# Attention and expert block on 8 cores: key weights loaded in whole rows, first normalisation moved first, two multiplications on VectorE, orders planned anew

## The edit

- The host's array `wqk` has 320 numbers in each row of each half: 64 of the keys' weights, and 256 in which the queries' weights of one head stand and the rest is zero. Before, the key weights were loaded as `wk_in` (64 numbers a row) and `wq_in` (the nonzero blocks alone); now each half `b` is loaded whole, in a load of its own.
- The product of both is made by two matmuls of 128 rows for each half, in place of eight of 32 rows. ScalarE copies both halves out of PSUM; before, ScalarE and VectorE took one part each.
- The load of the constants is issued ahead of the second load of x. VectorE normalises the first two tiles ahead of the other tiles' statistics.
- `normalise` of tiles 4 and 5 goes from GpSimd to VectorE; each tile has a semaphore of its own for it.
- The lists of all engines, the bank pairs in `TURNS` and `LAST_BANKS` are planned anew.

```diff
 TURNS = (
-    (KEY_W, 0, 0), (X_T, 0, 1), (X_T, 1, 2), (KEY, 0, 0), (X_T, 2, 1), (KEY, 1, 2), (SCORE, 0, 0), (KEY, 2, 1),
+    (X_T, 0, 0), (KEY, 0, 1), (X_T, 1, 2), (X_T, 2, 0), (KEY, 1, 2), (SCORE, 0, 1), (KEY, 2, 0), (SCORE, 1, 2),
...
-LAST_BANKS = (6, 2, 3, 4)
+LAST_BANKS = (6, 4, 5, 2)
...
-        A_BANKS = (0, 1, 6, 7)
+        A_BANKS = [ps[:, 6 + b, 0:HB * C].rearrange("p (r c) -> p r c", r=HB) for b in range(2)]
...
             sp.dma_start(x_all[:, 0:GP, :], x[:, 0:GP, :]).then_inc(x_loaded, 16)
+            sp.dma_start(const[:, :], consts).then_inc(const_loaded, 16)
             sp.dma_start(x_all[:, GP:TILES, :], x[:, GP:TILES, :]).then_inc(x_rest_loaded, 16)
-            sp.dma_start(const[:, :], consts).then_inc(const_loaded, 16)
...
             subtract_max(2)
+            subtract_max(3)
             normalise(1)
-            subtract_max(3)
+            subtract_max(4)
             normalise(2)
-            subtract_max(4)
             normalise(3)
             subtract_max(5)
             second_rstd(0)
-            normalise(4)
-            normalise(5)
...
-            act.dma_start(wk_in[:, :, :], wqk[:, :, 0:C]).then_inc(wk_loaded, 16)
-            act.dma_start(wq_in[:, :, :], own_blocks()).then_inc(wq_loaded, 16)
+            for b in range(2):
+                act.dma_start(wqk_in[:, b, :], wqk[:, b, :]).then_inc(wqk_loaded[b], 16)
...
             key_weights(0)
+            key_weights(1)
             z_evac(0)
...
             first_norm_stats(0)
             first_mean_variance(0)
+            first_normalised(0)
             first_norm_stats(1)
+            first_mean_variance(1)
             first_norm_stats(2)
-            first_mean_variance(1)
-            first_normalised(0)
-            key_weights(1)
+            bias_of_mask()
             first_mean_variance(2)
             first_normalised(1)
-            bias_of_mask()
...
             inverse(4)
-            second_normalised(0)
+            normalise(4)
             apply_gate(2)
             apply_gate(3)
+            second_normalised(0)
...
-            def key_weights():
-                take_turn(KEY_W, 0)
-                pe.wait_ge(wk_loaded, 16)
-                pe.wait_ge(wq_loaded, 16)
-                for b in range(2):
-                    for copy in range(2):
-                        for r in range(HB):
-                            rows = slice(CH * r, CH * r + CH)
-                            last = t_.matmul(ps[half(copy), A_BANKS[r], C * b:C * b + C], wk_in[rows, b, :], wq_in[rows, b, :], start=True, stop=True)
+            def key_weights(b):
+                pe.wait_ge(wqk_loaded[b], 16)
+                for copy in range(2):
+                    last = t_.matmul(ps[C * copy:C * copy + C, 6 + b, 0:HB * C], wqk_in[:, b, 0:C], wqk_in[:, b, C:], start=True, stop=True)
                 last.then_inc(a_done, 1)
...
             warm_up(4)
-            key_weights()
+            key_weights(0)
+            key_weights(1)
             x_transpose(0)
+            fill_keys(0)
             x_transpose(1)
-            fill_keys(0)
             x_transpose(2)
             fill_keys(1)
             scores(0)
```

More of the change, by code:

```diff
@@ L55 @@
 NCONST = K_FWG + E
-KEY_W, X_T, KEY, VAL, GATE, SCORE, PROB_T, X2_T, LOGIT, HIDDEN, B2 = (
-    "key_w", "x_t", "key", "val", "gate", "score", "prob_t", "x2_t", "logit", "hidden", "b2")
+X_T, KEY, VAL, GATE, SCORE, PROB_T, X2_T, LOGIT, HIDDEN, B2 = (
+    "x_t", "key", "val", "gate", "score", "prob_t", "x2_t", "logit", "hidden", "b2")
 TURNS = (
-    (KEY_W, 0, 0), (X_T, 0, 1), (X_T, 1, 2), (KEY, 0, 0), (X_T, 2, 1), (KEY, 1, 2), (SCORE, 0, 0), (KEY, 2, 1),
[L65 to L70, removed]
+    (X_T, 0, 0), (KEY, 0, 1), (X_T, 1, 2), (X_T, 2, 0), (KEY, 1, 2), (SCORE, 0, 1), (KEY, 2, 0), (SCORE, 1, 2),
+    (X_T, 3, 1), (SCORE, 2, 0), (VAL, 0, 2), (SCORE, 3, 1), (KEY, 3, 0), (GATE, 0, 2), (B2, 0, 1), (SCORE, 4, 0),
+    (PROB_T, 0, 2), (GATE, 1, 1), (SCORE, 5, 0), (PROB_T, 1, 2), (VAL, 1, 1), (GATE, 2, 0), (PROB_T, 2, 2),
+    (PROB_T, 3, 0), (VAL, 2, 2), (PROB_T, 4, 1), (X2_T, 0, 0), (HIDDEN, 0, 2), (LOGIT, 0, 1), (HIDDEN, 1, 0),
+    (HIDDEN, 2, 1), (PROB_T, 5, 2), (X2_T, 1, 0), (HIDDEN, 3, 2), (LOGIT, 1, 1), (HIDDEN, 4, 0), (HIDDEN, 5, 2),
+    (HIDDEN, 6, 1), (X2_T, 2, 0), (HIDDEN, 7, 2), (LOGIT, 2, 0), (HIDDEN, 8, 1), (HIDDEN, 9, 2), (HIDDEN, 10, 0),
+    (HIDDEN, 11, 1),
 )
@@ L93, in build @@
         b2_all = sb("b2_all", [P, 2, EP, C])
-        wk_in = sb("wk_in", [P, 2, C])
-        wq_in = sb("wq_in", [P, 2, C])
+        wqk_in = sb("wqk_in", [P, 2, C + HB * C])
         wgvo_in = sb("wgvo_in", [P, 2 * HC + 2 * C])
@@ L137, in build @@
         ps = ctx.enter_context(nc.psum_tensor("ps", [P, 8, BANK], F32))
-        A_BANKS = (0, 1, 6, 7)
+        A_BANKS = [ps[:, 6 + b, 0:HB * C].rearrange("p (r c) -> p r c", r=HB) for b in range(2)]
         x_loaded, x_rest_loaded, const_loaded, wgvo_loaded = (
             sem(n) for n in ("x_loaded", "x_rest_loaded", "const_loaded", "wgvo_loaded"))
-        wk_loaded, wq_loaded = sem("wk_loaded"), sem("wq_loaded")
+        wqk_loaded = [sem(f"wqk{b}_loaded") for b in range(2)]
         mask_loaded, w1_loaded, w2_loaded, stored = (sem(n) for n in ("mask_loaded", "w1_loaded", "w2_loaded", "stored"))
@@ L147, in build @@
         a_done = sem("a_done")
-        wkey_ready = [sem(f"wkey{n}_ready") for n in range(2)]
+        wkey_ready = [sem(f"wkey{b}_ready") for b in range(2)]
         small_ready, bias_ready = sem("small_ready"), sem("bias_ready")
@@ L161, in build @@
             sem(n) for n in ("score_done", "score_added", "max_done", "sub_done", "exp_done"))
-        sum_done, inv_ready, prob_ready, probT_done, probT_read = (
-            sem(n) for n in ("sum_done", "inv_ready", "prob_ready", "probT_done", "probT_read"))
+        sum_done, inv_ready, probT_done, probT_read = (
+            sem(n) for n in ("sum_done", "inv_ready", "probT_done", "probT_read"))
+        prob_ready = [sem(f"prob{p}_ready") for p in range(TILES)]
         att_done, gate_done, oproj_done, res_done = (sem(n) for n in ("att_done", "gate_done", "oproj_done", "res_done"))
@@ L221, in readers @@
                 return [(gelu_done, 2 * i + 2)]
-            if what == KEY_W:
-                return [(wkey_ready[0], 1)]
             if what == X_T:
@@ L227, in readers, with key_columns @@
                       LOGIT: lg_ready, B2: b2_ready}[what], i + 1)]
[L229 to L237, removed]
+        def key_columns(b):
+            return wkey[:, :].rearrange("p (r b c) -> p b r c", r=HB, b=2)[:, b]
         block = ctx.enter_context(nc.Block())
@@ L318, in normalise @@
                 pr = heads(prob[:, p, :])
-                g_.tensor_tensor(pr, pr, over_keys(row_inv[:, p, :]), ALU.mult).then_inc(prob_ready, 1)
+                g_.tensor_tensor(pr, pr, over_keys(row_inv[:, p, :]), ALU.mult).then_inc(prob_ready[p], 1)
             first_rstd(0)
@@ L346, in _ @@
             a_ = nc.scalar
-            act.dma_start(wk_in[:, :, :], wqk[:, :, 0:C]).then_inc(wk_loaded, 16)
-            act.dma_start(wq_in[:, :, :], own_blocks()).then_inc(wq_loaded, 16)
-            def key_weights(n):
-                act.wait_ge(a_done, 1)
-                a_.activation(key_columns(n), key_weights_ps(n), ACT.Copy, scale=score_scale).then_inc(wkey_ready[n], 1)
+            for b in range(2):
+                act.dma_start(wqk_in[:, b, :], wqk[:, b, :]).then_inc(wqk_loaded[b], 16)
+            def key_weights(b):
+                act.wait_ge(a_done, b + 1)
+                a_.activation(key_columns(b), A_BANKS[b], ACT.Copy, scale=score_scale).then_inc(wkey_ready[b], 1)
             def z_evac(n):
@@ L422, in _ @@
             exps(0)
+            val_evac(0, 1)
             val_evac(0, 0)
-            val_evac(0, 1)
             exps(1)
@@ L427, in _ @@
             key_evac(3, 1)
+            gate_tanh(0)
+            b2_evac()
+            exps(2)
             probT_evac(0)
-            exps(2)
-            gate_tanh(0)
             gate_tanh(1)
@@ L433, in _ @@
             probT_evac(1)
+            exps(4)
+            gate_tanh(2)
             val_evac(1, 0)
+            probT_evac(2)
             val_evac(1, 1)
-            exps(4)
-            probT_evac(2)
-            val_evac(2, 0)
             probT_evac(3)
@@ L441, in _ @@
             val_evac(2, 1)
-            b2_evac()
-            gate_tanh(2)
+            val_evac(2, 0)
+            probT_evac(4)
             load_gelu()
-            probT_evac(4)
             gelu(0)
             gelu(1)
-            choice_tanh(0)
             gelu(2)
             gelu(3)
+            probT_evac(5)
+            choice_tanh(0)
             gelu(4)
-            probT_evac(5)
             gelu(5)
@@ L457, in _ @@
             gelu(9)
+            choice_tanh(1)
             gelu(10)
             gelu(11)
-            choice_tanh(1)
             gelu(12)
@@ L498, in first_normalised, with key_weights @@
```

(107 more changed lines are left out.)

3 lines of the change are left out of this document (2 added, 1 removed).

## What the kernel has to compute

```python
def _L0_conv_ref(m, msa_mask, gamma, beta, Wq, Wk, Wv, Wg, bg, Wo, bo):
    x = (m - mu) * jax.lax.rsqrt(var + LN_EPS) * gamma + beta
    q = (x @ Wq).reshape(B, S, I, h, ch)
    k = (x @ Wk).reshape(B, S, I, h, ch)
    v = (x @ Wv).reshape(B, S, I, h, ch)
    gate = jax.nn.sigmoid(x @ Wg + bg).reshape(B, S, I, h, ch)
    a = jnp.einsum('bsihc,btihc->bihst', q, k) / np.float32(np.sqrt(ch))
    a = jax.nn.softmax(a + bias, axis=-1)
    o = (gate * jnp.einsum('bihst,btihc->bsihc', a, v)).reshape(B, S, I, h * ch)
    return o @ Wo + bo

def _L0_ffn_ref(x, Wg, bg, W1, b1, W2, b2):
    top_w, top_i = jax.lax.top_k(xf @ Wg + bg, TOP_K)
    w_dense = ...   # softmax of the two, at their places
    for e in range(E):
        h = jax.nn.gelu(xf @ W1[e] + b1[e], approximate=False)
        out = out + w_dense[:, e:e + 1] * (h @ W2[e] + b2[e])

x = x + _L0_conv_ref(_ln_c(x), ...)          # x is (1, 64, 96, 64)
t = t + _L0_ffn_ref(_ln_t(t), ...)
```

## The kernel as it stood

| | before |
|---|---|
| time, median of 3 | 61.69 us |
| profiled execution, its own time | 61.43 us |
| span of that execution, slowest core | 59.1 us |
| TensorE busy | 50.3 us (85%) |
| VectorE busy | 42.2 us (71%) |
| ScalarE busy | 39.1 us (66%) |
| GpSimd busy | 34.5 us (58%) |
| mean granted TensorE clock, cores | 0.971 to 1.000 |

### Its profile

The page is one execution under the profiler, slowest core; times in us unless marked ns, Lnnn a source line. Parts: engine busy times, 40 slices in busy tenths (PEclk is TensorE's granted clock), DMA queues, the critical chain, the costliest instruction groups (busy, mean ns, idle before and its releaser), DMA issues.

```text
span 59.1 us, 2760 instructions; the slowest of 8 cores (58.0 to 59.1 us)
## 1 busy us (share of the span) xinstructions
PE 50.3 (85%) x1144; PEld 39.3 (67%) x1144; DVE 42.2 (71%) x175; ACT 39.1 (66%) x90; POOL 34.5 (58%) x48
## 2 busy tenths in 40 slices
PE   3991569997954999899999999999999999899520
PEld 2630459765814687697886969799799769886510
DVE  1923485394999999958996385548976999895850
ACT  0340084409799999899999999398099559916400
POOL 5850542607379997985392079946039986995000
PEclk9999999999999999999999999999999999999997
DMA  0468600179000470000000000000000001020001
GB/s 0 126 94 160 232 0 0 22 222 438 39 0 0 80 272 14 6 11 0 6 11 0 0 11 0 0 11 0 0 11 0 0 11 40 5 50 11 0 16 29
DMA packets 2128, 2.85 MB, mean 48 GB/s; under 512 B 1092, under 2 KB 1732, under 8 KB 1988
## 3 DMA queue, kind: packets, MB, share of 16 engines
q1 hardware_dynamic: 1584, 2.54, 14.8%
q10 hardware_dynamic: 532, 0.13, 1.0%
HBM read 2.48 MB, written 0.20 MB: 45 GB/s over the span
## 4 chain that ended last, share of the span: by engine, by line
PE 58%; ACT 11%; DVE 11%; DMA 9%; issue 4%; POOL 2%; ACTq 2%; DVEq 0%
PE ps L966 15%; PE ps L958 14%; DMA wq_in<-in_wqk 9%; PE ps L842 6%; ACT hid L401 6%; PE ps L914 4%; PE ps L891 4%; PE ps L899 3%; PE ps L924 3%; ACT gate_t L380 3%; DVE row_sum L544 2%; DVE pick L609 2%; PE ps L880 2%; POOL prob L319 2%; PE ps L808 1%
## 5 line engine op out<-in xcount | busy, mean ns | idle before, releaser
L401 ACT ACTIVATE hid<-ps,const 128x256 f32<-128x256 f32 x48 | 18.4, 499 | 3.5 <-PE ps L958 3.5
L966 PE MATMUL ps<-w_sb,hid 128*64 128x64 f32 x384 | 12.8, 223 | 0.9 <-ACT hid L401 0.9
L966 PEld LDWEIGHTS ps<-w_sb,hid 128*64 128x64 f32 x384 | 11.9, 138 | 2.0 <-ACT hid L401 1.1
L958 PE MATMUL ps<-z,w_sb 64*64 64x256 f32 x192 | 11.7, 382 | 0.0
L297 POOL TENSOR_TENSOR b_parts<-b_all,wexp 128x512 f32<-128x512 f32 x6 | 6.2, 1050 | 6.2 <-issue 5.5
L958 PEld LDWEIGHTS ps<-z,w_sb 64*64 64x64 f32 x192 | 7.1, 133 | 2.2
L314 POOL TENSOR_TENSOR score<-score,row_max 128x512 f32<-128x512 f32 x6 | 6.3, 1042 | 3.2 <-DVE row_max L540 3.2
L319 POOL TENSOR_TENSOR prob<-prob,row_inv 128x512 f32<-128x512 f32 x6 | 6.3, 1043 | 2.4 <-DVE row_inv L548 1.7
L638 DVE SCALAR_TENSOR_TENSOR x_all<-ps,wexp,x_all 128x64 f32<-128x64 f32 x20 | 4.7, 278 | 1.6 <-PE ps L966 1.3
L842 PE MATMUL ps<-z_both,wkey 64*64 64x128 f32 (+1 forms) x64 | 5.3, 463 | 0.5 <-ACT z_both L361 0.5
L367 ACT ACTIVATE keys<-ps 128x512 f32<-128x512 f32 (+1 forms) x6 | 2.9, 524 | 3.4 <-PE ps L842 3.3
(11 more groups left out here) (78 smaller groups left out, 85.9 us busy)
## 6 DMA issues: line engine op xcount, KB each, us to landing
w_sb<-in_w SPq DMA_DIRECT2D x1, 1024.0 KB, 4.8
w_sb<-in_w SPq DMA_DIRECT2D x1, 512.0 KB, 4.1
wgvo_in<-in_wgvo SPq DMA_DIRECT2D x1, 320.0 KB, 4.8
mask_bias<-in_mask SPq DMA_DIRECT2D x1, 192.0 KB, 4.3
x_all<-in_x SPq DMA_DIRECT2D x1, 128.0 KB, 4.2
out<-x_all SPq DMA_DIRECT2D x2, 64.0 KB, 1.6
x_all<-in_x SPq DMA_DIRECT2D x1, 64.0 KB, 1.9
wk_in<-in_wqk ACTq DMA_DIRECT2D x1, 64.0 KB, 4.8
```

The lines of the kernel that those rows point to most:

```text
L401: last = a_.activation(hid[:, m, e, :], pair_of(HIDDEN, u)[:, e, GT * f:GT * f + GT], ACT.Gelu, bias=col(K_B1 + 2 * (m % BP) + e))
L958: last = t_.matmul(dst[half(b), e, GT * f:GT * f + GT], w1_sb[half(e), c:c + C], z2[half(e), g, :], start=True, stop=True)
L966: last = t_.matmul(dst[half(i), :], hid[:, 2 * u + f, e, tok], w2_sb[:, 2 * (2 * (u % EP) + f) + e, :], start=(f == 0), stop=(f == 1))
```

## On the chip

Faster: a run takes 1.0% less time than it did.

| | before | after |
|---|---|---|
| time, median of 20 runs | 61.72 us | 61.52 us |
| ratio to before | | 0.9897 (0.986 to 0.9935) |
| profiled execution, its own time | 61.43 us | 60.88 us |
| span, slowest core | 59.1 us | 58.8 us |
| span, median core | 58.8 us | 57.3 us |

The kernel became 1.0% faster: 61.72 x 0.9897 = 61.1 us. The ratio compares executions in which no group of cores was slowed; of the others of the kernel after, four had two cores at a mean TensorE clock of 0.85 and took 63.9 to 65.4 us, and six took 61.5 to 62.7, which is why its plain median lies only 0.2 us lower.

The account below looks back on a forecast made before the run. It took the chain from key-weight load over their product to first scores to bound the start, with gains travelling to the end nearly whole: 61.7 - 0.9 (start) - 0.3 (clock) + 0.1 (VectorE) = 60.6 us, range 59.4 to 61.9.

Parts of the forecast that it names:

- the early part of the mechanism: From weight loads to first scores: whole-row loads land earlier, the key product and first key fill start earlier, net about 0.9 us.
- the way from the start to the end: After the first scores: what the start gains should travel to the end nearly whole, as the engines there are nearly full.
- the gain of TensorE's clock: Second key fill: without the long gap TensorE may reach full speed earlier, worth up to 1 us, 0.3 counted.
- Both loads in by about 5.2 us, 1.2 us earlier: Start: two whole-row loads of the weights, with half as many pieces, land by about 5.2 us, 1.2 us earlier.
- The two halves of the product cost 1.8 us: Key product on full rows: two blocks cost 1.8 us in place of 0.81 if the two copies overlap.
- First key fill at 7.3 us: After the key product: the first fill of keys starts near 7.3 in place of 8.41 us.
- Net 0.9 us at the first scores: First scores: earlier key fill, less 0.35 us given back for the second tile's transposition, nets about 0.9 us.
- x's second part lands as before, near 5.3 us: Start: x's second part, now queued behind the constants, should still land near 5.3 us, where its statistics start.
- TensorE may reach full speed earlier, worth up to 1 us, of which 0.3 is counted: Second key fill, at half the later speed (1.96 us against 1.07): closing the long gap may bring full speed earlier.
- VectorE's multiplications add 1.2 us to it and cost 0.1 us: Two multiplications moved from GpSimd add some 1.2 us to VectorE, mostly absorbed by its waits; 0.1 us taken off.
- From 14 to 22 us VectorE and ScalarE are nearly full, from 32 to 45 us TensorE is never idle, so what the start gains travels to the end nearly whole: Middle and late stretches: VectorE and ScalarE busy 7.68 and 7.42 of 8 us, TensorE never idle; start's gain nearly kept.
- The rival that the prediction named: Start: larger weights delay each other and x to 6.4 us or more, product adds 1 us; 62.5 us; slower over 0.5%: 0.14.

## Afterwards

### Why the prediction was right, and which of its steps missed

The forecast was 60.6 us, 1.8% faster; measured was 1.0%, or 61.1 us. The direction, the range and the early part of the mechanism held; the way from the start to the end did not. That the number came out as near as it did is in part luck: the sum had the gain of TensorE's clock too small, and nothing for what is lost behind the start, and the two errors have opposite signs.

**The main cause.** The gain is won in the first 13 us, by two things together. The key weights land earlier: TensorE begins their product at 3.9 us in place of 6.6 (median of the cores). And TensorE, which now goes from the warm-up matmuls to the product with hardly a pause, goes from half speed (1.2 GHz) to full speed (2.4 GHz) for good at 4.3 to 7.0 us in place of 11.5 to 13.9. At the second scores the changed kernel is 2.2 us ahead. With the warm-up lengthened in the old kernel, which changes the clock and leaves the product where it was, the second scores started at 11.07 in place of 12.96 us and the cores at full clock ended about 1.1 us earlier. With whole rows alone in the old kernel, the cores whose clock rose early ended at 55.3 to 55.8 us and those with a late rise at 56.8 to 58.6, against 58.0 to 59.1 before. That kernel took 60.8 and 61.1 us beside 61.6 for the old one (two executions, no interval): the new orders and the product of full rows show no gain over it.

The missing pause alone does not bring the early clock. With whole rows and the old product of 32 rows TensorE also went on almost at once, at 4.2 to 4.6 us, and only three of eight cores kept full speed from then on. With the product of full rows behind the four warm-up matmuls all 40 cores of five profiled executions were at full speed by 7.1 us, one of which lost it again for 3.4 us. So the dearer product may have helped here; this was not tried by itself.

**What took it back.** TensorE's instructions come in blocks of 16 KB (9 blocks, 0.15 MB in the page). Before, the first block had mostly started at 10 us, ahead of the 1 MB load of the first expert weights. In the changed kernel this load is under way when the block is wanted, and the block starts at 13.5 to 15.7 us. TensorE meanwhile is earlier, and stands still for 0.34 to 2.02 us in the middle of the 32 matmuls that spread the experts' second bias and wait for nothing. Further stops later, the longest beside the load of the second expert weights (0.2 to 1.2 us), bring the sum to 0.8 to 2.9 us. They differ by core, and the core with the most ends last: 58.8 us, against 59.1 for the last core before. With the first of these loads issued 1.8 us later the first block went ahead of it and the first stop vanished on all cores, in two profiled executions, and the seven cores with an early, unreduced clock ended at 55.6 to 56.3 us. The kernel did not become faster by this, though: in all eight executions two to six cores had a mean granted clock of about 0.86, in the traced ones 0.81 from 12.7 to 15.8 us on, and it took 63.0 to 64.5 us.

That the load holds up the block is shown by this. Why the load is ahead of it is only in part shown. The new key product has 48 instructions fewer (4 matmuls in place of 16, each of which counts four times in the trace), so that TensorE has begun 183 weight loads and matmuls when the load is issued, in place of 230; and with the load out of the way the block came at 10.8 to 11.4 us, later than before although TensorE was ahead. With 48 instructions added back the stop lay 24 matmuls further forward, behind the third of the 32 in place of the 27th, so its place is a count of instructions. But the block was in front of the load on one core only; the other seven had lost their early clock. And a core of the old kernel had its block at 13.9 us too, without a stop, as TensorE came to the place only at 18 us.

A second thing holds back the time, and the profiled execution does not show it. In 22 executions of the changed kernel 34 of the 176 cores have a mean granted clock of 0.960 to 0.972, mostly 0.971, which is what 3.4 us at half speed makes. These cores ended at 59.0 us (median), the 134 others that were not at 0.85 at 57.3. In 11 of the 22 executions the core that ended last was one of them. On the five traced cores with such a mean (two of the kernel before, two of the old kernel with whole rows, one of the changed kernel with the load of the expert weights later) the clock had risen early, fell back at 7.1 to 8.7 us and rose again; that it did so in these executions is inferred from the mean, as they were not traced.

The Trainium skill says in "Runtime: NRT & Kernel Launch", section "Instruction fetch mechanics", that a sequencer refills its instruction memory in 16 KiB blocks over a DMA queue of its own while it executes, and that crossing a block is mostly hidden. The size agrees with this trace, and in the kernel before the crossings were hidden; in the changed kernel they were not, and cost up to 2.02 us at once.

Point by point:

- *Both loads in by about 5.2 us, 1.2 us earlier.* The second landed at 4.4 to 4.6 us on five cores and at 5.3 to 5.7 on three; on the slowest core at 5.5, 0.9 us earlier. *The two halves of the product cost 1.8 us.* The second took 1.12 us on the slowest core; the first ran in time that had been idle. *First key fill at 7.3 us.* Measured 7.18. *Net 0.9 us at the first scores.* Measured 1.26 for the median core, and 0.86 from the slowest core before to the slowest after.
- *x's second part lands as before, near 5.3 us.* Missed: 5.7 to 6.2 us, and on seven cores TensorE then waits 0.5 to 0.8 us for VectorE at the transposition of the next tiles. With the old order of loads and whole rows it landed at 3.8 to 5.7, and the second scores started as early as 9.3 us on a core with an early clock; the changed kernel has them at 10.5 at best, in a second profiled execution at 10.1. This was read from traces and not tried by itself.
- *TensorE may reach full speed earlier, worth up to 1 us, of which 0.3 is counted.* The mechanism was right and its size too small: 0.9 us between the first two scores in the changed kernel, and 1.9 us by the second scores where it was the only thing changed. The trace of before had the rate already (1.96 us for the third key fill against 1.07 for the fourth, which is as large); counting 0.3 of it was a guess about whether, not about how much.
- *VectorE's multiplications add 1.2 us to it and cost 0.1 us.* They take 1.38 us on the slowest core, and nothing is seen to wait for them. With both put back on GpSimd behind a step that waits for VectorE, and the new orders kept, TensorE waits 2.2 us for the transposition of tile 4 on every core. Whether GpSimd could have done them in time from another place was not tried.
- *From 14 to 22 us VectorE and ScalarE are nearly full, from 32 to 45 us TensorE is never idle, so what the start gains travels to the end nearly whole.* This is the step that failed. Of 2.2 us at the second scores the median core keeps 1.5, the slowest 0.3, and the time 0.6 us. A busy share of 13.00 of 13 us told of the late stretch, but nothing in the sum looked at what TensorE needs besides data, its instructions, and at what the DMA queues carry when the next block is due.

The rival that the prediction named, loads that delay each other so far that the time is 62.5 us, did not come: no load on the chain landed later than 6.2 us.

### What to carry to other kernels

Look for idle time marked "issue" in the middle of a run of equal matmuls, and put the instruction queue's packets beside the large loads. Here the load came to be issued 1.3 us earlier (median), and a block of instructions stood behind a megabyte of weights, by another amount on each core; issuing it 1.8 us later put the block in front. Compare matmuls of one size early and late in the trace: here the factor of two was the clock (granted 0.50 against 1.00), and a longer warm-up alone, which saves no work, won 1.1 us at the end. On several cores forecast the last one, not the median: here the median gained 1.5 us and the time 0.6. And try the parts of a change alone: the old kernel with whole rows alone took 60.8 and 61.1 us, about as little as with the whole change.

### What the runs showed of the hardware

- TensorE had begun 443 weight loads and matmuls when it stopped for its first late block, on every core that stopped there, also with 48 instructions added in front, and it went on 2.2 to 2.4 us after the block's packet began.
- The rise of TensorE's clock was decided by small things: in the changed kernel with 13 warm-up matmuls of 16 columns in place of one of 256, seven of eight cores rose at 13.6 to 16 us and one at 4.6, which made 60 against 56.1 us. In three more executions one, three and four cores ended at 56.1 to 56.3 us and the others at 59.3 to 61.1.
- A third level beside half and full. Core 0 of the changed kernel with the load of the first expert weights issued later, 7 to 12 us and 17 to 45 us:

```profile
7.00:12.00 5.00, 3.87 (x104) 3.19 (x104) 4.15 (x14) 3.05 (x8) 3.02 (x5) 1.00 0.05 15
17.00:45.00 28.00, 27.96 (x609) 21.55 (x611) 20.46 (x90) 22.67 (x55) 15.86 (x20) 0.81 0.08 25
```

  It came in at 12.7 to 15.8 us, mostly stayed to the end and cost such cores some 5 us. Cores had it in pairs, 0 with 1, 2 with 3, 4 with 5 and 6 with 7, in 33 of the 34 executions in which a core has a mean clock under 0.9. In the profiled executions it was met only where the clock had been full from 3.7 to 7.1 us on, in the old kernel with a longer warm-up too, and never on a core that rose after 10 us. Means of 0.83 in three of seven untraced executions of the kernel before, on one chip, show that it comes there as well. The Trainium skill tells in "TensorE: Matmul & The Clock Gate", part 1, of a peak-current limiter that takes a whole die to 13/16 of the clock when three of its cores run dense matmuls. The level agrees (0.81); that it takes a whole die does not: cores 0 and 1 had it where 2 and 3 of the same die kept 1.0, in an execution with four such cores, two on each die. What sets it off was not tried.
